# Front products with 128 rows, and one PSUM bank for each router block

### What is the reference?

```python
h = layernorm(x) * (1 + ca) + sa              # x is 4 x 1024 x 128, modulated by c @ wmod
q, k, v = h @ Wq + bq, h @ Wk + bk, h @ Wv + bv   # 16 heads of 8
qf, kf, vf = rfft(q), rfft(k), rfft(v)        # over the tokens, 513 frequencies
idx = top_k(abs(qf).mean(-1), 64)
attn = softmax((qf.real * kf.real).sum(-1)[idx] / sqrt(8))
of = broadcast(qf.mean(over frequencies)); of[idx] = attn * vf.real[idx]
x = x + ga * (irfft(of) @ Wo + bo)
h = layernorm(x) * (1 + cb) + sb              # 4096 tokens
scores = softmax(h @ Wr + br)                 # 64 experts; a column sort and a top-k by groups make the mask
fs = masked(scores) / sum
out = sum_e (silu(h @ Wup_e + bup_e) * (h @ Wgate_e + bgate_e) * fs_e) @ Wdown_e + fs @ bdown
x = x + gb * out
```

### What was edited?

Six things are edited. The 1-row product of the forward stage becomes 257 more columns of a 128-row product. The 64-row spread product in f32 becomes one 128-row product in f32r, with the weights' high part in rows 0 to 63 and the rest in rows 64 to 127; the selection product gets 64 rows of zeros. The projection by Wo runs batch by batch, four blocks at a time, and VectorE copies half of the results. The 1-row bias product of the logits becomes a 128-row product with zeros below the first row. The four router blocks get logit banks and turn banks of their own, and the last block's input is turned into banks 0 and 1. The first two blocks are modulated by ScalarE alone, the exponentials of block 0 come ahead of the fourth block's normalisation, and turns and keys move behind the last logits. GpSimd splits the first raw weight as soon as the head weights are ready.

```diff
 forward(c):
-    if c == 0 and par == 0:
-        mm(bank[2 * b][:, 0:NRE[0]], quad[0:1, 1, c, D * b:D * (b + 1)],
-           rows_sb[0:1, W_ODD:W_ODD + NRE[0]], start=False, stop=False, skip_group_check=True)
+    wide = HALF if c == 0 else QUARTER - 1      # imaginary part, with 257 alternating columns in fold 0
 spread_heads(i):
-    exp = sel_sb[0:BH, S_EXP + P * b:S_EXP + P * (b + 1)]
-    mm(bank[b % 2][:, 0:n], exp, attn[:, lo:lo + n], start=True, stop=True)
+    exp = exp_sel[:, P * b:P * (b + 1)]
+    mm(bank[b % 2][:, 0:NRE[0] + 1], exp, weights[:, lo - par:lo - par + NRE[0] + 1], start=True, stop=True)
 project_out(i):
-    par = i // AH
-    pe.wait_ge(ore_ready, B * (par + 1))
-    pe.wait_ge(oim_ready, B * (par + 1))
...
+    par, b = i // B, i % B
+    pe.wait_ge(ore_ready, i + 1)
+    pe.wait_ge(oim_ready, i + 1)
+    for c in range(AH):
...
 VectorE, head weights:
-    v.tensor_scalar(attn[:, :], attn[:, :], hstat[:, 3:4], None, ALU.mult).then_inc(attn_ready, 1)
+    link(v.tensor_scalar(weights[0:BH, :], attn[:, :], hstat[:, 3:4], None, ALU.mult))
+    v.scalar_tensor_tensor(out=weights[BH:P, :], in0=attn[:, :], scalar=hstat[:, 3:4],
+                           in1=weights[0:BH, :].bitcast(F32), op0=ALU.mult,
+                           op1=ALU.subtract).then_inc(attn_ready, 1)
-    pool.wait_ge(ore_ready, 2 * B)
+    pool.wait_ge(attn_ready, 1)
     split(0, w_raw[0][:, :, :], wup_hi[:, :, :], wup_lo[:, :, :])
 banks:
-        logit_bank = (bank[6], bank[2], bank[3], bank[6])
-        turn_bank = (bank[7], bank[5])
+        logit_bank = (bank[6], bank[7], bank[2], bank[3])
+        turn_bank = (bank[6], bank[5], bank[7], bank[4])
+            return bank[(0 if g == AH - 1 else 4) + b // 2]      # in_bank(g, b)
 turn_in(g):
-                if g >= 1:
-                    pe.wait_ge(h2_act, 2 * g)
-                    pe.wait_ge(h2_dve, 2 * g)
+                if g in (1, 2):
+                    pe.wait_ge(h2_act, CHANNEL_MOD[g - 1])
+                if g == 3:
+                    pe.wait_ge(inv_read, AH)
 bias(g), out of logits(g):
-                mm(logit_bank[g][:, :], ones[0:1, :], br_sb[:, :].unsqueeze(1).broadcast_to([1, 8, E]),
+                mm(logit_bank[g][:, :], ones, br_sb[:, :].unsqueeze(1).broadcast_to([P, 8, E]),
 TensorE order:
             inverse(2)
+            bias(0)
             logits(0)
             turn_in(1)
             inverse(3)
+            bias(1)
             logits(1)
             turn_in(2)
+            bias(2)
+            bias(3)
             turn_in(3)
             logits(2)
-            turn_probs(0)
             logits(3)
-            turn_probs(1)
-            turn_probs(2)
-            turn_probs(3)
+            for g in range(AH):
+                turn_probs(g)
 ScalarE order:
             modulate(1)
+            load_table(ACT.Exp)
             exponents(0)
+            act.wait_ge(rexp, 1)
             load_table(ACT.Sqrt)
             normalise(FOLDS + 3, lns, (3, 3 + AH))
             modulate(2)
             load_table(ACT.Exp)
+            exponents(1)
             modulate(3)
-            exponents(1)
+            exponents(2)
+            exponents(3)
             keep_probs(0)
-            exponents(2)
             keep_probs(1)
-            exponents(3)
```

More of the change, by code:

```diff
@@ L68 @@
 V_C, V_UP, V_GATE, V_ALL = 0, B, B + KT, B + 2 * KT
-W_Q, W_K, W_V, W_O, W_L, W_ODD, W_ALL = 0, P, 2 * P, 3 * P, 4 * P, 4 * P + 1, 4 * P + 1 + NRE[0]
+W_Q, W_K, W_V, W_O, W_L, W_ALL = 0, P, 2 * P, 3 * P, 4 * P, 4 * P + 1
+T_AT = (0, 2 * HALF + NRE[0])
+T_ALL = 4 * HALF + NRE[0]
+CHANNEL_MOD = (4, 8, 10, 12)
+CHANNEL_MOD_DVE = (0, 0, 2, 4)
 def token_order():
@@ L90, in transform_tables @@
                           -np.sin(2 * np.pi * ((shifted * odd) % L) / L)], axis=1)
-    fwd = fwd.reshape(FOLDS, P, 2 * HALF).transpose(1, 0, 2)
+    fwd = fwd.reshape(FOLDS, P, 2 * HALF)
+    alternate = np.zeros((P, NRE[0]))
+    alternate[0] = np.arange(NRE[0]) % 2
+    fwd = np.concatenate([fwd[0][:, 0:NRE[0]], alternate, fwd[0][:, NRE[0]:], fwd[1]], axis=1)
     t = token_order()[:HALF, None]
@@ L123, in selectors @@
             c[row, S_EXP + b * P + ch] = 1.0
+            c[BH + row, S_EXP + b * P + ch] = 1.0
     return c
@@ L179, in build @@
         folded = put(stage(r_of), "folded", [P, 2, FOLDS, 2, B * D])
-        tabf_sb = put(stage(r_table), "tabf_sb", [P, FOLDS, 2 * HALF])
+        tabf_sb = put(stage(r_table), "tabf_sb", [P, T_ALL])
         tabi_sb = put(stage(r_tabi), "tabi_sb", [P, A, HALF])
         xf = put(stage(r_freq), "xf", [P, B, 2, HALF])
-        qf = put(stage(r_q), "qf", [P, B, 2, NRE[0]])
+        s = stage(r_q)
+        qf = put(s, "qf", [P, B, 2, NRE[0]])
+        weights = put(s, "weights", [P, NF + 1], F32R)
         vf = put(stage(r_vf), "vf", [P, B, NF])
@@ L199, in build @@
         energy = put(s, "energy", [BH, NF])
-        nsel = put(s, "nsel", [BH, NF + 1], F32R)
+        nsel = put(s, "nsel", [P, NF + 1], F32R)
         masked = put(s, "masked", [BH, NF])
         sel_sb = put(s, "sel_sb", [P, S_ALL])
-        exp_sel = put(s, "exp_sel", [BH, B * P], F32R)
-        attn = put(s, "attn", [BH, NF])
-        av = put(s, "av", [P, NRE[0]])
+        exp_sel = put(s, "exp_sel", [P, B * P], F32R)
+        attn = put(s, "attn", [BH, NF + 1])
+        av = put(s, "av", [P, 2, NRE[0]])
         s = stage(r_att)
@@ L228, in build @@
         s = stage(r_table)
-        s[0] += 8 * HALF * FOLDS
+        s[0] += -(-4 * T_ALL // 32) * 32
         gsign = put(s, "gsign", [P, B * D])
@@ L249, in build @@
         wr_sb = sb("wr_sb", [P, E])
-        br_sb = sb("br_sb", [1, E])
+        br_sb = sb("br_sb", [P, E])
         r_w = region(4 * 4 * KT * P)
@@ L277, in build @@
         hstat = sb("hstat", [BH, 4])
-        sm = sb("sm", [P, 2, 4, 8])
+        sm = sb("sm", [P, AH, 4, 8])
         gmin = sb("gmin", [P, NG])
@@ L347, in build @@
         y_act = sem("y_act")
+        y_dve = sem("y_dve")
+        zeros_ready = sem("zeros_ready")
         y_fixed = sem("y_fixed")
@@ L461, in _ @@
             for c in range(FOLDS):
-                sp.dma_start(tabf_sb[:, c], tabv[:, c]).then_inc(ld_tabf[c], 16)
+                n = slice(T_AT[c], (T_AT + (T_ALL,))[c + 1])
+                sp.dma_start(tabf_sb[:, n], tabf[:, n]).then_inc(ld_tabf[c], 16)
             sp.dma_start(cst_sb[:, :], cst).then_inc(ld_cst, 16)
@@ L647, in _ @@
             load_table(ACT.Exp)
+            act.wait_ge(ld_sel, 16)
+            nc.scalar.copy(exp_sel[:, :], sel_sb[:, S_EXP:S_EXP + B * P]).then_inc(sel_ready, 1)
             for i in range(2 * B):
@@ L659, in _ @@
                 nc.scalar.copy(vf[:, b, par * NRE[0]:par * NRE[0] + n], bank[i % 4][:, 0:n]).then_inc(v_kept, 1)
-            act.wait_ge(ld_sel, 16)
-            nc.scalar.copy(exp_sel[:, :], sel_sb[0:BH, S_EXP:S_EXP + B * P]).then_inc(sel_ready, 1)
+            act.wait_ge(smax_ready, 1)
+            nc.scalar.activation(attn[:, 0:NF], masked[:, :], ACT.Exp, bias=hstat[:, 1:2],
+                                 scale=1.0 / (DH ** 0.5 + 1e-8), accum_out=hstat[:, 2:3]).then_inc(exp_ready, 1)
             act.wait_ge(qmean_mm, 1)
@@ L664, in _, with imaginary @@
                                  scale=1.0 / NF).then_inc(qmean_ready, 1)
-            act.wait_ge(smax_ready, 1)
-            nc.scalar.activation(attn[:, :], masked[:, :], ACT.Exp, bias=hstat[:, 1:2],
-                                 scale=1.0 / (DH ** 0.5 + 1e-8), accum_out=hstat[:, 2:3]).then_inc(exp_ready, 1)
             act.wait_ge(qmean_ready, 1)
-            for i in range(2 * B):
+            def imaginary(i):
                 par, b = i // B, i % B
@@ L675, in _, with keep_y @@
                                      ACT.Copy, scale=qmean[:, 1, b:b + 1]).then_inc(oim_ready, 1)
-            for i in range(A):
+            def keep_y(i):
                 act.wait_ge(y_mm, i + 1)
                 nc.scalar.copy(yf[:, i, :], bank[4 + i % 4][:, :]).then_inc(y_act, 1)
+            for i in range(6):
+                imaginary(i)
+            keep_y(0)
+            keep_y(2)
+            imaginary(6)
+            imaginary(7)
+            keep_y(4)
+            keep_y(6)
             def modulate(g):
                 act.wait_ge(tr_mm, g + 1)
-                for b in range(2):
-                    nc.scalar.activation(batch(h2t, g, b),
-                                         bank[4][:, 2 * P * b:2 * P * (b + 1)].rearrange("p (s q) -> p s q", s=2),
+                for b in range(B if g < 2 else 2):
+                    part = slice(2 * P * (b % 2), 2 * P * (b % 2 + 1))
+                    nc.scalar.activation(batch(h2t, g, b), in_bank(g, b)[:, part].rearrange("p (s q) -> p s q", s=2),
                                          ACT.Identity, scale=camod[:, 1, b:b + 1],
@@ L695, in exponents @@
                     ins = nc.scalar.activation(logit[:, g % 2, j, :], logit_bank[g][:, E * j:E * (j + 1)], ACT.Exp,
```

(143 more changed lines are left out.)

32 lines of the change are left out of this document (18 added, 14 removed).

### What does the profiler show before the change?

One profiled execution on the slowest core, in us unless ns is written; L12 is line 12 of the kernel. 1 busy time (PEld: TensorE's weight loads), 2 busy tenths in 40 slices (PEclk: granted clock), 3 DMA queues, 4 the chain that ended last, 5 costly groups with the idle time before them and its releaser, 6 DMA issues.

```text
span 489.9 us, 5187 instructions
## 1 busy us (share of the span) xinstructions
PE 447.2 (91%) x1648; PEld 297.8 (61%) x1648; DVE 400.6 (82%) x779; ACT 265.6 (54%) x405; POOL 259.3 (53%) x122
## 2 busy tenths in 40 slices
PE   2899998999977899999999999997839999899995
PEld 2475456944555677777777777775624656565563
DVE  5976584249853999999999999999999879997782
ACT  4306753312656587777777887775553433452321
POOL 0000220550001389988988898886554675576652
PEclk9999995699955699999999999999978999999999
DMA  9641000000000954444444566730009997893003
GB/s 265 241 157 53 1 0 2 0 0 1 0 3 0 252 202 189 172 173 172 183 189 185 215 258 258 269 118 0 2 1 295 323 316 263 296 348 131 0 1 86
DMA packets 26080, 68.84 MB, mean 141 GB/s; under 512 B 2628, under 2 KB 11460, under 8 KB 25285
## 3 DMA queue, kind: packets, MB, share of 16 engines
q1 hardware_dynamic: 21554, 66.40, 38.0%
q10 hardware_dynamic: 4498, 2.12, 1.5%
HBM read 37.05 MB, written 29.36 MB: 136 GB/s over the span
## 4 chain that ended last, share of the span: by engine, by line
DVE 46%; PE 40%; POOL 5%; issue 4%; ACT 2%; DMA 2%; SPq 0%; DVEq 0%; ACTq 0%; POOLq 0%
PE keys_ps L1623 9%; DVE keys_ps L1099 6%; DVE keys L1103 5%; DVE keys_ps L1100 5%; DVE keys L1102 5%; PE keys_ps L1357 3%; PE keys_ps L1485 3%; PE keys_ps L1617 3%; DVE keys_ps L1081 3%; PE keys_ps L1619 2%; PE keys_ps L1618 2%; DVE keys L1082 2%; PE keys_ps L1341 2%; POOL hid_lo L568 2%; PE wide_ps L1341 2%
## 5 line engine op out<-in xcount | busy, mean ns | idle before, releaser
L552 POOL TENSOR_TENSOR held<-silu,gate 128x1024 f32<-128x1024 f32 x56 | 134.4, 2405 | 32.1 <-ACT gate L745 27.3
L568 POOL TENSOR_TENSOR hid_lo<-hid,hid_hi 128x1024 fp32r<-128x1024 f32 x31 | 73.7, 2380 | 42.3 <-ACT hid_hi L793 42.3
L742 ACT ACTIVATE silu<-wide_ps,cols_sb 128x1024 f32<-128x1024 f32 x64 | 71.5, 1118 | 34.3 <-PE wide_ps L1556 34.3
L745 ACT ACTIVATE gate<-wide_ps,cols_sb 128x1024 f32<-128x1024 f32 x64 | 71.5, 1117 | 17.9 <-PE wide_ps L1556 17.9
L793 ACT ACTIVATE hid_hi<-hid 128x1024 fp32r<-128x1024 f32 x31 | 32.8, 1058 | 71.7 <-DVE hid L1269 67.3
L1623 PE MATMUL keys_ps<-hid,wdown_sb 128*128 128x512 f32 x132 | 64.6, 616 | 7.5 <-DVE hid L1269 7.5
L1269 DVE TENSOR_TENSOR hid<-back,wide_ps 128x1024 f32<-128x1024 f32 x49 | 57.9, 1215 | 10.2 <-issue 9.6
L1554 PE MATMUL wide_ps<-h2hi,wup_hi 128*128 128x512 f32 x128 | 57.6, 450 | 1.3 <-ACT probt L702 1.3
L1554 PE MATMUL wide_ps<-h2hi,wgate_hi 128*128 128x512 f32 x128 | 51.3, 401 | 0.0
L1555 PE MATMUL wide_ps<-h2hi,wup_lo 128*128 128x512 f32 x128 | 51.2, 400 | 0.0
L1556 PE MATMUL wide_ps<-h2lo,wgate_hi 128*128 128x512 f32 x128 | 51.1, 399 | 0.0
(11 more groups left out here) (254 smaller groups left out, 884.3 us busy)
## 6 DMA issues: line engine op xcount, KB each, us to landing
spill<-held SPq DMA_DIRECT2D x52, 512.0 KB, 2.6
back<-spill SPq DMA_DIRECT2D x52, 512.0 KB, 4.9
x_sb<-in_x SPq DMA_DIRECT2D x8, 256.0 KB, 5.5
tabi_sb<-in_tabi SPq DMA_DIRECT2D x1, 2048.0 KB, 10.2
gated<-probt SPq DMA_DIRECT2D x4, 512.0 KB, 7.4
out_y<-res ACTq DMA_DIRECT2D x16, 128.0 KB, 2.0
tabf_sb<-in_tabf SPq DMA_DIRECT2D x2, 512.0 KB, 6.2
w_raw<-in_wup SPq DMA_DIRECT2D x1, 1024.0 KB, 4.7
```

The costliest lines, as they stand in the source:

```text
L552: nc.gpsimd.tensor_tensor(product_at(q).rearrange("p s c -> p (s c)"), silu[:, q % 2], gate[:, q % 2], ALU.mult).then_inc(pair_made, 1)
L568: nc.gpsimd.tensor_tensor(hid_lo[:, j % 2], hid[:, q % RING], hid_hi[:, j % 2].bitcast(F32), ALU.subtract).then_inc(low_made, 1)
L742: nc.scalar.activation(silu[:, q % 2], wide_ps[0][:, :], ACT.Silu, bias=cols_sb[:, V_UP + k:V_UP + k + 1]).then_inc(silu_ready, 1)
L745: nc.scalar.activation(gate[:, q % 2], wide_ps[1][:, :], ACT.Identity, bias=cols_sb[:, V_GATE + k:V_GATE + k + 1]).then_inc(gate_kept, 1)
```

### What were the times without the change?

| what | value |
|---|---|
| median of three runs | 489.64 us |
| the profiled execution's own time | 491.69 us |
| its span | 489.9 us |
| mean granted TensorE clock | 0.935 |
| TensorE matmul busy | 447.2 us, 91% |
| VectorE busy | 400.6 us, 82% |
| ScalarE busy | 265.6 us, 54% |
| GpSimd busy | 259.3 us, 53% |
| chain that ended last | VectorE 46%, TensorE 40%, GpSimd 5%, issue 4% |

### Did it help?

The edit saved 3.5% of the run time.

The kernel after takes 472.26 us, the median of four runs (471.61 to 473.88); the kernel before took 489.54 us in four runs (488.15 to 490.91). The ratio is 0.9652 with a 95% interval of 0.9615 to 0.969: 17.3 us, 3.5%, faster. The profiled execution took 473.88 us, with a span of 472.1 us and a mean granted clock of 0.955 (before: 0.935).

The account below looks back on a forecast made before the run. Up to 161 us the chain was taken to run mostly through TensorE, so savings ahead of the sort and up/gate products should arrive whole: 5 + 7 + 8 = 20 us, 489.6 to 469.6 us; predicted 469.5 us, between 463 and 479.

Parts of the forecast that it names:

- What bounds the time ahead of the sort: Up to 161 us: the chain runs mostly through TensorE, so time saved there should reach the end whole.
- Forward stage: First forward products: 1-row products hold TensorE at half rate; without them it rises within fold 0's first half, about 5 us less.
- Spread and projection: First spread to first inverse: f32r spreads and an earlier clock return, by some 85 us instead of 95, save 7 us.
- Router: After the fourth inverse: own banks let two bias products and the last turn fill TensorE's gap; keys some 8 us earlier.
- The sum: Whole kernel: savings of 5, 7 and 8 us make 20 us, from 489.6 to 469.6 us.
- middle term: The 7 us expected between first spread and first inverse, the stage then taking about 15.5 us.
- The way to a slower kernel: Clock falls where it held 1.0, as at the inverse blocks, and doubled modulation delays logits: over 20 us, near 493 us.

### Why the time was forecast well, and where the reasons were wrong

The main cause of the 17.3 us is the row count of a few small products. With products of 1 or 64 rows among those of 128, TensorE stayed longer at its 1.2 GHz level, and each change of row count cost time besides. With the same columns, the same order and the same count of instructions, 1 row instead of 128 in the products of the forward stage cost 3.6 us (472.43 to 476.07 us); 64 rows instead of 128 in the spread products cost 4.1 us (472.26 to 476.38 us); 1 row instead of 128 in the bias products, with the router's old banks and order, cost 5.9 us (471.92 to 477.84 us). Ahead of the up products, TensorE was at the half rate for some 64 us before (15 to 34, 75 to 95 and 136 to 161 us) and for some 23 us after (15 to 20, 71 to 78 and 129 to 141 us). A kernel with the row counts alone changed was not run, so that they carry 13.6 of the 17.3 us is a sum of three separate edits, and the router's 5.9 us in it could be had from its banks and order nearly as well.

The forecast was 469.5 us in a range of 463 to 479 us, and 472.26 us were measured. Point by point:

- **What bounds the time ahead of the sort.** It said that the chain runs mostly through TensorE until 161 us, and that time saved there should arrive whole. The up products started 20.4 us earlier (161.13 to 140.76 us), and the profiled execution ended 17.8 us earlier. From the first up product to the end it took 331.3 us, against 328.8 us before. In that stretch, at the waits for VectorE's counts, the clock fell in every changed kernel and not in the kernel before: for some 3 us in four kernels (328.6 to 329.1 us to the end), and for some 7 us in two (330.1 us) and in the kernel after. So about 1.3 us of the 2.6 us go with the longer fall, and the other 1.3 us stay open; the profiled execution was also the slowest of its four. The rest of the saved time does arrive.
- **Forward stage, about 5 us.** The cause was right: with the 1-row products back among 128-row ones, the half rate held until behind them (6.38 us for a dozen instructions that took 2.76 us otherwise). From the first forward product to the first spread, 4.3 us were gained. A part that the forecast did not have is the change of row count itself: at half rate this dozen takes 6.3 us from start to start, and the same columns in 128-row products alone take 5.1 us.
- **Spread and projection, about 7 us.** It gained 8.4 us, from 22.54 to 14.12 us. The clock fell in the wait for the weights, as forecast. It came back 7.6 us behind the first spread; the forecast had some 10 us (85 against 75.3 us, in the times of the kernel before). Some 3.7 us of the gain belong to the row count (17.22 us with 64 rows against 13.56 us in a kernel with 128 rows and the same start), of which 1.8 us are the changes of row count at an unchanged clock; the other 5 us come with one pass in f32r and projections batch by batch. The prices of a spread were misread: it was not 1.19 us against 0.22 us but, from its start to that of the next product at the 1.2 GHz level, 0.63 us before (75.34 to 75.97) and 0.38 us after (72.40 to 72.78), since 1.19 us is what the profile shows for two instructions up to the end of the last.
- **Router, about 8 us from own banks: the step that failed.** It said that own banks let two bias products and the last turn fill the idle time, and that this would bring the keys earlier. The stage gained 6.2 us, but with banks, order and waits put back to what they were the kernel took 471.92 us and the stage 24.34 us, as long as with the change. What gave the time back in that kernel was the 128-row bias product: the clock fell to 0.5 at 124 us and was at 1.00 again from 128 us, where with a 1-row bias it stayed at 0.5 until behind the first up products. Own banks are a second way to the same gain: with a 1-row bias they are worth 4.6 us (477.84 to 473.28 us), with a 128-row bias nothing that the runs show. That ScalarE limits what remains was right: in the kernel after, the last logits wait for ScalarE's exponentials and modulation (2.74 us of idle time before them), and the turns behind them for its exponentials again.
- **The sum.** 5 + 7 + 8 was 20 us, against 4.3 + 8.4 + 6.2 and 1.4 us from the start and the inverses, less 2.6 us at the end. It came out 2.8 us too fast, with a router term too large by 2 us and a middle term too small by 1.4 us. That the total is so near is in part luck: the router term was named for one cause and paid by another, and the misses of the other terms cancel in part.
- **The way to a slower kernel.** The clock held 1.00 through the four inverse blocks, which took 31.82 us instead of 32.67, and ScalarE's doubled modulation delayed nothing there.

On the half rate at the start: in the kernel before, 257-column instructions took 0.51 us at 15.5 us and 0.24 us at 34.6 us. The Trainium skill, in "TensorE: Matmul & The Clock Gate", section "What's actually happening", says that "the default state is throttled, and activity releases the throttle". The rows agree on the throttled start; but with 1-row products among the others, 12.6 us of activity (15.5 to 28.1 us) did not release it, and it was released only some 6 us behind them. The same page's table in "Why this matters for your kernels" says that one product of 32 rows takes as long as one of 128. No run here has products of 32 rows. With 1 row, two instructions of 257 columns took 1.16 us from start to start at half rate, or 0.58 us each, and four of 128 rows with as many columns or two fewer took 1.97 us, or 0.49 us each, so here the narrow ones took longer.

### What carries over to other kernels?

Where TensorE runs at half rate although it is busy, look for products that use few rows among the others, and try them with 128 rows, the rest of them zeros: they stream the same columns, took no longer here, and gave 3.6 to 5.9 us at each of three places, at the third only as long as the gap ahead of it was not filled in another way. Before reworking banks and order to fill a gap, test whether the clock comes back by itself behind the gap; the two remedies here were worth 4.6 and 5.9 us alone and not more together. When a change bundles several edits, a square of two edits on and off shows what their sum hides.

### What did the runs show of the hardware?

- The row count of a few products decided at which level a busy TensorE worked. Shown busy without a gap, it stayed at 1.2 GHz from 124 to 139 us with two 1-row bias products among the others (477.84 us), and was back at 2.4 GHz by 128 us with 128-row ones (471.92 us). With 64-row products among the others it did rise, 5 us later than with 128 (83 against 78 us). Whether the rows themselves count, or the short stalls at the changes of row count that the next point shows, was not separated.
- At one and the same level, a change of row count between neighbouring products costs time: some 0.3 us each at half rate in the forward stage (6.31 against 5.10 us for the same columns, four changes), and 0.6 us in a round of eight projections and two spreads (2.73 against 2.14 us at a granted clock of 0.50). The profile shows TensorE as busy across these stalls; only the starts tell them.
- At the start of the profile the granted clock is told as 1.00 while instructions take twice their later time (0.51 against 0.24 us for 257 columns, from 15 to 34 us in the kernel before). There the durations have to be read, not the clock.
- The same kernel's clock changes at different moments in different executions or under edits elsewhere. The unchanged forward stage ended at 34.62 us in one kernel and at 36.2 to 36.6 us in four others, and the waits for the counts dropped the clock in the kernel after with 1.78 and 0.65 us of idle time, but not in the kernel before with 2.29 and 0.67 us. Differences of up to 2 us between single profiles of this kernel say nothing by themselves.
